# State terms in a chain of their own, masking in the maximum's instruction, and another split of a normalisation, in a 16-image transformer kernel

## What was changed

The state terms of F, I and G (steps FC, IC, GC) are now products of their own in every slot that has a back part, not in the last slots alone; they add to the bank that the input terms left. The mask matmul of S1 banks 4 to 11 is gone, and their VectorE step becomes two fused instructions, each adding the mask and taking the maximum of one head's 256 keys, where one reduce over 512 stood. In HALF, ScalarE no longer copies the second half's partial sum from PSUM; VectorE reads it from PSUM with scale and addition in one instruction. In the layernorm the addition of epsilon and the sign change of the mean move to VectorE, and the last multiplication moves to GpSimd. All step lists are new; the steady ones of TensorE and VectorE are shown (a prime marks a step of the slot before).

```diff
@@ -87,76 +87,77 @@
...
-PE_ORDER = """S1_4' I' S1_5' S2_10' S1_6' S2_11' X' S1_7' S1_8' PV_2' S1_9' XT1 S1_10' S1_11' PV_3' Q K QR_1 MT KR_1 G'
-    S2_0 QR_2 S2_1 KR_2 WO S2_2 S2_3 V S2_4 S2_5 PV_0 S1_0 SUM S2_6 S2_7 S1_1 XT2 PV_1 S1_2 S2_8 S2_9 S1_3 F""".split()
+PE_ORDER = """S1_9' S2_11' S1_10' XT1 S1_11' PV_2' PV_3' Q MT K QR_1 KR_1 G' KR_2 S2_0 GC' S2_1 S2_2 QR_2 WO S2_3 S2_4 V
+    S2_5 S2_6 S1_0 S1_1 PV_0 S2_7 SUM S1_2 XT2 S2_8 PV_1 S1_3 S1_4 S2_9 F S2_10 X S1_5 S1_6 FC I S1_7 S1_8
+    IC""".split()
...
-DVE_ORDER = """M_2' HALF_0' SHIFT1' LOGITS' SOFTMAX' M_3' M_4' C_0' M_5' M_6' M_7' M_8' M_9' XT1 M_10' M_11' NEG HALF_1'
-    DOTS_0 NORM' DOTS_1 DOTS_2 C_1' WO STATS2 DOTS_3 DOTS_4 SHIFT2 CLO' M_0 M_1 XT2 STATS1 USC""".split()
+DVE_ORDER = """M_6' HALF_0' M_7' M_8' M_9' M_10' XT1 M_11' NEG HALF_1' NORM' DOTS_0 C_0' DOTS_1 DOTS_2 C_1' WO STATS2
+    DOTS_3 DOTS_4 M_0 M_1 M_2 XT2 LOGITS M_3 CLO' USC' M_4 STATS1 SOFTMAX M_5""".split()
...
 SLOTS = IMAGES + 2
-STATE_APART = SLOTS - 3
+STATE_APART = 2
 FINAL = SLOTS - 1
@@ -310,10 +311,9 @@
         ident = sb("ident", [P, P])
         ident_b = sb("ident_b", [P, P], BF16)
         minus_ident_b = sb("minus_ident_b", [P, P], BF16)
-        mask_qk = sb("mask_qk", [P, P], BF16)
+        mask_qk = sb("mask_qk", [P, S], BF16)
         same_image = sb("same_image", [P, P])
         neg_half = sb("neg_half", [P, TILES])
-        eps = sb("eps", [P, TILES])
         spare = sb("spare", [P, 1])
         max_spare = sb("max_spare", [P, 4])
 
@@ -529,7 +529,7 @@
         LN_COUNT = [lambda t: t + 2, lambda t: t - 1]
 
         def ln_stats(eng, slot, which):
-            bn, mv, _ = LN[which]
+            bn, mv, ln = LN[which]
             src = residual(slot, -1 if which == 0 else 2).rearrange("p (i c) -> p i c", i=TILES)
             eng.memset(spare[:, :], 0.0)
             for i in range(TILES):
@@ -540,19 +540,17 @@
             for i in range(TILES):
                 last = eng.bn_aggr(mv[:, i, :], bn[:, i, :])
             last.then_inc(mv_done[which], 1)
-
-        def ln_rstd(eng, slot, which):
-            _, mv, ln = LN[which]
             wait(eng, mv_done[which], slot, LN_COUNT[which])
-            eng.tensor_tensor(ln[:, 0, :], mv[:, :, 1], eps[:, :], ALU.add).then_inc(eps_done[which], 1)
+            eng.tensor_scalar(ln[:, 2, :], mv[:, :, 0], -1.0, None, ALU.mult)
+            eng.tensor_scalar(ln[:, 0, :], mv[:, :, 1], EPS, None, ALU.add).then_inc(eps_done[which], 1)
+
+        def ln_scale(eng, slot, which):
+
+            _, _, ln = LN[which]
             wait(eng, eps_done[which], slot, LN_COUNT[which])
             eng.tensor_tensor(ln[:, 1, :], ln[:, 0, :], neg_half[:, :], ALU.pow).then_inc(rstd_done[which], 1)
-
-        def ln_shift(eng, slot, which):
-            _, mv, ln = LN[which]
             wait(eng, rstd_done[which], slot, LN_COUNT[which])
-            eng.scalar_tensor_tensor(out=ln[:, 2, :], in0=mv[:, :, 0], scalar=-1.0, in1=ln[:, 1, :],
-                                     op0=ALU.mult, op1=ALU.mult).then_inc(shift_done[which], 1)
+            eng.tensor_tensor(ln[:, 2, :], ln[:, 2, :], ln[:, 1, :], ALU.mult).then_inc(shift_done[which], 1)
 
         def ln_apply(eng, slot, which):
             _, _, ln = LN[which]
@@ -673,8 +671,8 @@
             for m, one in ((ident, 1.0), (ident_b, 1.0), (minus_ident_b, -1.0)):
                 pool.affine_select(out=m[:, :], in_=m[:, :], compare_op=ALU.not_equal, fill=one, base=0,
                                    pattern=[[-1, P]], channel_multiplier=1).then_inc(consts_set, 1)
-            pool.affine_select(out=mask_qk[:, :], in_=mask_qk[:, :], compare_op=ALU.is_ge, fill=MASKED, base=0,
-                               pattern=[[-1, P]], channel_multiplier=1).then_inc(consts_set, 1)
+            pool.affine_select(out=mask_qk[:, :], in_=mask_qk[:, :], compare_op=ALU.is_ge, fill=MASKED, base=P,
+                               pattern=[[-1, S]], channel_multiplier=1).then_inc(consts_set, 1)
             for par in range(2):
                 pool.memset(v_pad[:, par], 1.0).then_inc(pads_set, 1)
             pool.wait_ge(consts_set, 7)
@@ -691,7 +689,7 @@
             pool.wait_ge(qkv_in, 16)
             split_weights(WQ, WF)
             pool.wait_ge(ffn_in, 16)
-            ln_rstd(pool, BEFORE_FIRST, 0)
+            ln_scale(pool, BEFORE_FIRST, 0)
 
             for name, n, slot in steps("POOL"):
                 if name == "SPLIT" and slot.t == 0:
@@ -711,9 +709,9 @@
                     pool.affine_select(out=own_keys, in_=own_keys, compare_op=ALU.is_ge, fill=0.0, base=0,
                                        pattern=[[0, heads], [1, P]], channel_multiplier=-1).then_inc(probs_masked, 1)
                 elif name == "RSTD2" and slot.back:
-                    ln_rstd(pool, slot, 1)
+                    ln_scale(pool, slot, 1)
                 elif name == "RSTD1" and slot.next_front:
-                    ln_rstd(pool, slot, 0)
+                    ln_scale(pool, slot, 0)
 
 
             pool.wait_ge(spilled, 16 * RING)
@@ -825,8 +823,10 @@
                     wait(act, pv_done, slot, lambda t: PV_GROUPS * (t - 1) + 2 * n + 2)
                     wait(act, attn_ready, slot, lambda t: 2 * (t - 1))
                     wait(act, sum_ready, slot, lambda t: 3 * (t - 1) + n)
-                    act.activation(first_v[:, :], pv[:, 0], ACT.Copy, scale=low16)
-                    act.activation(second_sum[:, n], pv[:, 1], ACT.Copy, scale=low8[n]).then_inc(parts_ready, 1)
+                    last = act.activation(first_v[:, :], pv[:, 0], ACT.Copy, scale=low16)
+                    if n == 0:
+                        last = act.activation(second_sum[:, 0], pv[:, 1], ACT.Copy, scale=low8[0])
+                    last.then_inc(parts_ready, 1)
                 elif name == "LN1" and slot.next_front:
                     ln_apply(act, slot, 0)
                 elif name == "CHI" and slot.back and slot.t + 1 < SLOTS:
@@ -851,7 +851,6 @@
         @block.vector
         def _(dve):
             dve.memset(same_image[:, :], 0.0)
-            dve.memset(eps[:, :], EPS)
             dve.memset(spare[:, :], 0.0).then_inc(dve_set, 1)
             dve.wait_ge(dve_set, 1)
             for i in range(2):
@@ -883,7 +882,6 @@
             dve.tensor_copy(gate_b[:, 2, :], half_col[:, 2, :]).then_inc(c_ready, 1)
             dve.wait_ge(hidden_in[0], HIDDEN_DMAS)
             ln_stats(dve, BEFORE_FIRST, 0)
-            ln_shift(dve, BEFORE_FIRST, 0)
 
             def split_state_lo(slot):
                 wait(dve, c_hi_ready, slot, lambda t: t)
@@ -958,38 +956,32 @@
                                       ALU.subtract).then_inc(stage_emptied[JOB_BANK[name]], 1)
                 elif name == "DOTS" and slot.has("SUM"):
                     tok_dots(dve, slot, n)
-                elif name == "SHIFT2" and slot.back:
-                    ln_shift(dve, slot, 1)
                 elif name == "SOFTMAX" and slot.has("SUM"):
                     tok_softmax(dve, slot)
                 elif name == "STATS1" and slot.next_front:
 
                     wait(dve, hidden_in[1 - slot.par], slot, lambda t: HIDDEN_DMAS * ((t + 1) // 2 + 1))
                     ln_stats(dve, slot, 0)
-                elif name == "SHIFT1" and slot.next_front:
-                    ln_shift(dve, slot, 0)
                 elif name == "M" and slot.front:
+                    if n == 0:
+                        wait(dve, max_parts_ready, slot, lambda t: t)
                     wait(dve, s1_full, slot, lambda t: S1_BANKS * t + n + 1)
-                    if n >= 4:
-
-                        dve.tensor_reduce(row_max[:, 1, 2 * n - 8:2 * n - 6],
-                                          s1[:, n % S1_RING, :].rearrange("p (h k) -> p h k", h=2), AX_X, ALU.max)\
-                           .then_inc(s1_emptied, 1)
-                    else:
-
-                        dve.memset(max_spare[:, n:n + 1], 0.0)
-                        for m in range(4):
-                            at = s1[:, n % S1_RING, m * P:(m + 1) * P]
-                            last = dve.tensor_tensor_reduce(at, at, mask_qk[:, :], 1.0, LOWEST, ALU.add, ALU.max,
-                                                            row_max[:, 0, 4 * n + m:4 * n + m + 1])
-                        last.then_inc(s1_emptied, 1)
+                    i, keys = (0, P) if n < 4 else (1, S)
+                    heads = 4 * P // keys
+                    first = 4 * n if i == 0 else 2 * (n - 4)
+                    dve.memset(max_spare[:, n % 4:n % 4 + 1], 0.0)
+                    for m in range(heads):
+                        at = s1[:, n % S1_RING, m * keys:(m + 1) * keys]
+                        last = dve.tensor_tensor_reduce(at, at, mask_qk[:, S - keys:S], 1.0, LOWEST, ALU.add, ALU.max,
+                                                        row_max[:, i, first + m:first + m + 1])
+                    last.then_inc(s1_emptied, 1)
                 elif name == "HALF" and slot.middle:
 
```

(71 more changed lines are left out.)

## The program it belongs to

```python
h = tok(x)                          # 3 Haar levels, bands scaled by softmax(flat @ Wd + bd), synthesis back
h = h + attn(layernorm(h))          # 16 heads of 16 features, causal softmax(q k / 4) v, then Wo
h = h + ffn(layernorm(h))

def layernorm(x):
    return (x - mean(x)) / sqrt(var(x) + 1e-5)

def step(c, xt):                    # ffn: a scan over the 16 images
    ft = sigmoid(xt @ wf.T + c @ uf.T + bf)
    it = sigmoid(xt @ wi.T + c @ ui.T + bi)
    gt = tanh(xt @ wc.T + c @ uc.T + bc)
    return ft * c + it * gt
# result: tanh(x @ wo.T + c_final @ uo.T + bo)
```

## Where the time went without the edit

| | before |
|---|---|
| median of 3 runs | 569.57 us |
| the profiled execution, time | 572.36 us |
| the profiled execution, span | 570.6 us |
| TensorE (PE) busy | 484.8 us, 85% |
| VectorE (DVE) busy | 435.7 us, 76% |
| ScalarE (ACT) busy | 314.4 us, 55% |
| GpSimd (POOL) busy | 288.1 us, 50% |

### One profiled run, no edit

One profiled execution on the slowest core, in us unless ns is written; L12 is line 12 of the kernel. 1 busy time (PEld: TensorE's weight loads), 2 busy tenths in 40 slices (PEclk: granted clock), 3 DMA queues, 4 the chain that ended last, 5 costly groups with the idle time before them and its releaser, 6 DMA issues.

```text
span 570.6 us, 12428 instructions
## 1 busy us (share of the span) xinstructions
PE 484.8 (85%) x4472; PEld 402.4 (71%) x4472; DVE 435.7 (76%) x1587; ACT 314.4 (55%) x659; POOL 288.1 (50%) x484
## 2 busy tenths in 40 slices
PE   0068787999999999999999999999999999999850
PEld 0055555878787877788687878788778887787750
DVE  6756689777978788887878798878788676866366
ACT  0433366475655756474747566565547475655353
POOL 7354579766356635755475736562574140323022
PEclk9997599999989999999899999999899999999995
DMA  7542403061404432160506150524015041210029
GB/s 274 171 115 67 107 29 100 2 165 40 133 2 103 103 79 54 40 167 7 126 1 150 57 130 3 123 66 103 11 40 113 14 100 41 73 40 1 1 35 260
DMA packets 46989, 46.28 MB, mean 81 GB/s; under 512 B 5328, under 2 KB 45392, under 8 KB 46672
## 3 DMA queue, kind: packets, MB, share of 16 engines
q1 hardware_dynamic: 37808, 37.37, 24.2%
q10 hardware_dynamic: 7488, 6.56, 4.7%
q0 software_dynamic: 1632, 1.57, 1.8%
HBM read 9.56 MB, written 6.29 MB: 28 GB/s over the span
## 4 chain that ended last, share of the span: by engine, by line
PE 61%; DVE 17%; ACT 5%; issue 5%; POOL 4%; DMA 4%; SPq 3%; DVEq 0%; ACTq 0%
PE stage L1077 36%; PE s L1194 6%; PE pv L1239 6%; PE s L1220 4%; PE s L1191 3%; SPq L594 3%; PE stage L1071 3%; DMA q_stack<-q_parts 2%; POOL ln L549 2%; ACT xn L562 2%; DVE xo L1042 2%; DVE row_max L975 2%; DVE hidden L927 1%; PE stage L1060 1%; DMA tok_x<-x_in 1%
## 5 line engine op out<-in xcount | busy, mean ns | idle before, releaser
L711 POOL TENSOR_SCALAR_AFFINE_SELECT probs<-probs 128x256 f32<-128x256 f32 (+1 forms) x192 | 100.1, 530 | 151.1 <-ACT probs L839 148.6
L839 ACT ACTIVATE probs<-s 128x512 f32<-128x512 f32 x192 | 107.6, 598 | 29.9 <-PE s L1220 27.4
L975 DVE TENSOR_REDUCE row_max<-s 128x2 f32<-128x512 f32 x128 | 83.9, 685 | 40.9 <-PE s L1194 40.7
L1077 PE MATMUL stage<-xt_hi,w_hi 128*128 128x256 f32 x314 | 97.0, 309 | 4.3 <-DVE xt_lo L957 2.1
L1077 PE MATMUL stage<-xt_hi,w_lo 128*128 128x256 f32 x314 | 90.0, 287 | 0.0
L1077 PE MATMUL stage<-xt_lo,w_hi 128*128 128x256 f32 x314 | 89.8, 286 | 0.0
L1194 PE MATMUL s<-k_stack,q_stack 96*128 96x256 bf16 (+1 forms) x512 | 76.2, 256 | 8.4 <-DMA q_stack<-q_parts 3.7
L801 ACT ACTIVATE gate<-stage,gate_b 128x256 f32<-128x256 f32 x90 | 37.7, 471 | 71.3 <-PE stage L1077 71.3
L983 DVE CUSTOM_DVE_ANT_0 s<-s,mask_qk 128x128 f32<-128x128 f32 x256 | 65.6, 322 | 7.0 <-issue 7.0
L1220 PE MATMUL s<-q_stack,k_stack 98*128 98x256 bf16 (+1 forms) x512 | 67.6, 255 | 1.4 <-ACT probs L839 1.0
L1077 PEld LDWEIGHTS stage<-xt_hi,w_hi 128*128 128x128 f32 x314 | 61.6, 196 | 8.7 <-issue 5.3
(11 more groups left out here) (152 smaller groups left out, 1175.9 us busy)
## 6 DMA issues: line engine op xcount, KB each, us to landing
q_stack<-q_parts SPq DMA_DIRECT2D x96, 128.0 KB, 3.3
k_stack<-k_parts SPq DMA_DIRECT2D x48, 128.0 KB, 3.3
k_stack<-k_parts ACTq DMA_DIRECT2D x48, 128.0 KB, 3.2
tok_x<-x_in SPq DMA_DIRECT2D x8, 512.0 KB, 3.3
hidden<-tok_x SPq DMA_DIRECT2D x60, 64.0 KB, 2.1
out<-xo SPq DMA_DIRECT2D x10, 256.0 KB, 4.7
out<-hidden SPq DMA_DIRECT2D x8, 256.0 KB, 3.0
xo<-weights_in SPq DMA_DIRECT2D x1, 1792.0 KB, 13.3
```

The lines of the kernel that those rows point to most:

```text
L711: pool.affine_select(out=own_keys, in_=own_keys, compare_op=ALU.is_ge, fill=0.0, base=0, pattern=[[0, heads], [1, P]], channel_multiplier= ...
L839: act.activation(probs[:, n % PROB_RING, :], s2[:, n % 2, :], ACT.Exp, scale=SCALE)\
L975: dve.tensor_reduce(row_max[:, 1, 2 * n - 8:2 * n - 6], s1[:, n % S1_RING, :].rearrange("p (h k) -> p h k", h=2), AX_X, ALU.max)\
L1077: last = pe.matmul(dst, lhs, rhs, start=(clear and n == 0), stop=(n == len(terms) - 1), skip_group_check=not clear)
```

## Forecast, written ahead of the run

TensorE was taken to bound the middle slots, busy 259.24 of 270 us. 569.6 us less 15 for the mask matmuls, plus 3 to 4 given back, made 558 us, with 548 to 568 in 8 cases of 10.

## On the chip

Run time went down by 0.91%.

The changed kernel takes 563.42 us, median of 9 runs (562.49 to 565.74), against 569.57 us of the kernel before in 9 runs. The ratio is 0.9909, 95% interval 0.9885 to 0.9934: faster by 0.9%, about 5 to 6 us. The forecast was 558 us, in a range of 548 to 568 us: the time lies in the range, the gain of 5.2 us by the ratio is a little under half of the 11.6 us forecast. The profiled execution took 563.21 us with a span of 561.5 us.

The account below looks back on a forecast made before the run.

Parts of the forecast that it names:

- The sign and the place: Middle slots: mask matmuls leave TensorE, VectorE pays in longer maxima; faster by over 0.3% given 0.85.
- First failed step: TensorE, later S1 banks: removing 128 mask matmuls at 0.11 to 0.12 us each saves 15 us, nearly all on a busy engine.
- The 3 to 4 us expected back: Whole kernel: 3 to 4 us of the saving lost in waits on the maxima and new orders that fit less well.
- The size of the fused step: VectorE, later maxima: 256 columns cost some 0.38 us, two with memset 0.78 us against 0.64, so 0.15 us more a bank.
- VectorE's load: VectorE, middle slots: 1.2 us more a slot, about 26.5 of some 30 us, still below TensorE with thinner slack.
- Second failed step: HALF and layernorm: partial sum saves ScalarE about half a microsecond a slot, the split drops one engine crossing; both counted as nothing.
- The rival: Steady slots: ring waits and separate state terms cost 19 + 8 us against 15, about 581 us; slower given 0.09.
- The first part: S1 ring of two banks: TensorE waits out 0.15 us at each later bank; 19 us against the 15 saved.
- The second part: Stage banks: separate state terms hold them longer, another 0.5 us a slot, 8 us in all.

## Review

### Why the prediction was half right

**The sign and the place were right.** The forecast was that 128 mask matmuls leave TensorE, that VectorE pays in longer maxima, and that the sum is a gain, 558 us for 569.6. Measured: 563.4 us, ratio 0.9909 (0.9885 to 0.9934).

**The main cause of the measured outcome.** Leaving out the 128 mask matmuls frees 9 us of the kernel's time, not 15, and the change gives about 4 of these 9 back: 5.2 us are left, the changed kernel's ratio. With the mask matmuls left out of the kernel before, and nothing else changed, the time fell by 9.4 us (ratio 0.9835). Left out beside all the other edits, with a plain reduce for the maxima in both kernels, they were worth 9.1 us (1.0039 less 0.9879).

The 4 us given back can be added up in two ways, and their parts depend on what is changed first:

- Old orders first: the longer maxima took 13 us back, so that the exchange of matmul for masked maximum alone made the kernel 0.65% slower; the partial sum from PSUM with the new layernorm split returned 4.6 us; the new orders with separate state terms 4.3 us. That leaves 4.2 us given back.
- New orders first: all other edits without the exchange cost 2.2 us (ratio 1.0039); the longer maxima then cost 1.7 us more (0.9909 less 0.9879, with intervals that overlap). Together 3.9 us.

So neither the exchange nor the orders has a worth of its own. The exchange is a trade between two engines tied by a ring of two PSUM banks, and it gains only beside the edits that keep VectorE's extra work off TensorE's path.

**First failed step: 128 mask matmuls at 0.12 us, "15 us in all, nearly all on an engine that waits little".** This is the term that made the forecast too low. The 0.12 us from start to start is the price of the matmul, but not what its removal frees. With it out and VectorE's work untouched, the end moved 9.4 us, and two slots 1.33 us, not 1.9. Part of the reason is in the traces: some of these matmuls stood in runs of banks where VectorE's 0.64 us for a maximum sets the pace, and with them gone the weight loads' waits for the maxima doubled, from 3.5 to 7.4 us in 296 us. But TensorE's idle time grew by only 0.29 us in two slots, and its busy time fell by 1.62 us in place of 1.9 (the record has 15 matmuls fewer, for 16). What the rest of the shortfall is stays open. That the engine was 96% busy did not say that a shorter list would run through without new waits.

**The 3 to 4 us expected back, "in waits on the maxima and in new orders that fit less well".** The total is as forecast: 3.9 us counted in the new orders, 4.2 us in the old. Counted in the new orders even the two parts are the forecast ones, 1.7 us for the maxima and 2.2 us for the orders with the rest. That it comes out so small was in part luck, as the forecast gave no reason why it should not be the 13 us that the same maxima cost in the old orders. The size of the fused step was right: a masked maximum of 256 columns was forecast at 0.38 us and two to a bank at 0.78 us, and the changed kernel's VectorE timeline has them 0.38 us apart, and the next bank's first 0.77 us after this bank's first:

```profile
285.95 0.45 DVE L975 CUSTOM_DVE_ANT_0 s<-s,mask_qk 128x256 f32<-128x256 f32 x1
...
286.33 0.46 DVE L975 CUSTOM_DVE_ANT_0 s<-s,mask_qk 128x256 f32<-128x256 f32 x1
...
286.72 0.45 DVE L975 CUSTOM_DVE_ANT_0 s<-s,mask_qk 128x256 f32<-128x256 f32 x1
```

VectorE's load, forecast at 26.5 us a slot, came to 26.3 (52.50 us in two). What this costs on the path the load does not tell. With the old orders the longer maxima made a slot 1.15 us longer (61.62 less 59.32 us, over two), as much as the 1.2 us that they were forecast to add to VectorE's work, though VectorE stood idle for about 4 us a slot. Its busy time grew by more there, 2.3 us a slot (54.03 for 49.38 us in two), as other VectorE records became longer too. With the new orders the longer maxima cost 0.34 us a slot (60.03 less 59.36 us, over two), and 0.28 us of that is TensorE's wait for the small instruction that negates the maxima (2.8 us in five of ten slots; the kernel with the plain reduce has no such wait). The lists suggest why the ring costs so little, though no run took them apart: in the old one five S1 banks (7 to 11) come with no gate product between them, in the new one F and X stand between banks 4 and 5, FC and I between 6 and 7, and IC between 8 and 9, about 1.4 us each.

**Second failed step: partial sum and layernorm split "count as nothing".** The forecast put both at zero. Measured in the old orders, beside the exchange, they gave 4.6 us together; in the new orders no run takes them out, and there they are a part of the edits that cost 2.2 us in all. Two things in the traces bear on it. The old second-half sum has two SBUF operands; its records run from 0.42 to 1.51 us, and the one of 1.51 us at 299.39 us stands beside a GpSimd instruction that began at 299.29 us. These are its lines in the kernel before, durations in ns as min/median/max:

```profile
L991 DVE TENSOR_TENSOR second_sum<-second_sum x16: 418/426/1509, 81.2 to 523.7; 128x256 f32<-128x256 f32 x16
```

and of what replaced it, with one operand in PSUM:

```profile
L983 DVE SCALAR_TENSOR_TENSOR second_sum<-pv,side,second_sum x16: 471/473/485, 81.5 to 514.0; 128x256 f32<-128x256 f32 x16
```

The median is slower, the worst case a third. But this can be a small part at most: in the kernel with the exchange alone, against which the 4.6 us are measured, only two of the sixteen old sums last 1.54 us. The second is larger: the layernorm no longer goes back to VectorE for its shift, and TensorE's waits for the normalised rows fell from 4.7 to 1.7 us in some 307 us. The two edits were not run apart, so their shares stay open.

**The rival.** A slower time, 581 us, was given for a ring that makes TensorE wait out the longer part of every later maximum, 19 us against the 15 us saved, with 8 us more for separate state terms that hold the banks too long. The first part is what the exchange does when it is made alone: slower by 3.6 us, where 19 less 15 are 4, though here both terms were smaller, 13 us against 9.4. The second part was not borne out: with the new orders, joining the state terms again made the kernel 619 us. In orders made for joined terms no run shows their worth.

### What to carry to other kernels

A change that takes work from the busiest engine and gives it to the next must be priced at their meeting point: look where in the period the receiving engine's idle time lies, not how much there is. Take the instruction's start-to-start time as an upper bound of what its removal frees; here about 60% came through, in the old orders as in the new. Add up single edits in more than one order before giving any of them a worth of its own: the same longer maxima cost 13 us in one set of orders and 1.7 us in the other. And price a new instruction order together with the data-flow edit it was made for: here the exchange alone, and all the other edits without the exchange, each lost time, and together they gained.
